# A one-block vision tower on one core: position rows from the host, the class token's gate and up in four column groups, and the last store on another queue

## The edit

The host lays out the position table and the bias as two full tiles, and GpSimd adds them; the load moves to SyncE's queue behind the third input chunk. One warm-up product fewer is made. The class token is kept in all 128 partitions, and its gate and up use 4 groups of 32 output rows, 2 products deep, instead of one group of 8 rows, 8 products deep. Its transposes go to bank 7 instead of bank 6. ScalarE issues the last store. Several operations change their places in the lists of the engines.

```diff
-PW = 32
-CR = IC
+QR = 32
+QC = IC * QR // P
-WARM = 8
+WARM = 7
...
-        pw_sb = sb("pw_sb", [PW, P + C])
+        pw_sb = sb("pw_sb", [P, 2, C])
...
-        xq_cls = sb("xq_cls", [P, CC, 2 * CR - 1], BF16)
-        g_diag = sb("g_diag", [CR, CR])
+        xq_cls = sb("xq_cls", [P, CC, 2 * QR - 1], BF16)
+        g_diag = sb("g_diag", [P, P])
...
         # SyncE: loads
                 sp.dma_start(xw_sb[:, c, :], xw[c]).then_inc(ld_x[c], 16)
+                if c == 2:
+                    sp.dma_start(pw_sb[:, :, :], pw).then_inc(ld_pw, 16)
...
             sp.dma_start(wo_sb[:, :, :, :], wo).then_inc(ld_wo, 16)
+            sp.dma_start(h_sb[1:P, 0, :], cls_tok[1:P, :]).then_inc(ld_copies, 16)
...
-            for k, t in enumerate(ORDER):
+            for k, t in enumerate(ORDER[:-1]):
...
         # TensorE: gate_up of the class token
-                        for m in range(CR):
+                        for m in range(QC):
                             for c in range(CC):
-                                col = c * INNER + m * P
-                                last = nc.tensor.matmul(bank[2 + i][0:CR, 0:P], xq_cls[:, c, CR - 1 - m:2 * CR - 1 - m],
-                                                        tern[name][:, col:col + P],
-                                                        start=m == 0 and c == 0, stop=m == CR - 1 and c == CC - 1)
+                                for q in range(P // QR):
+                                    col = c * INNER + (q * QC + m) * P
+                                    last = nc.tensor.matmul(bank[2 + i][q * QR:(q + 1) * QR, 0:P],
+                                                            xq_cls[:, c, QR - 1 - m:2 * QR - 1 - m],
+                                                            tern[name][:, col:col + P],
+                                                            start=m == 0 and c == 0, stop=m == QC - 1 and c == CC - 1)
...
         # transpose_g2 of the class token
+                    pe.wait_ge(h1_ready, TILES + 1)
-                    nc.tensor.transpose(bankb[6][:, 0:CR], g2q[0:CR, k % 2, 0:P], eyeb[0:CR, 0:CR])\
+                    nc.tensor.transpose(bankb[7][:, 0:P], g2q[:, k % 2, 0:P], eyeb[:, :])\
...
-                if c == 1:
-                    pe.wait_ge(ld_pw, 16)
-                    nc.tensor.matmul(bank[7][:, 0:C], pw_sb[:, 0:P], pw_sb[:, P:P + C],
-                                     start=True, stop=True).then_inc(pos_psum, 1)
...
             attend_out(1, (wm_ready, 1))
+            mix(2)
             scores(3)
-            mix(2)
             scores(4)
+            transpose_xq(0, (proj_read, 9))
             attend_out(2, (h1_ready, 2))
-            transpose_xq(0, (proj_read, 9))
             transpose_probs(3, (pT_ready, 2))
             gate_up(0)
+            mix(3)
+            transpose_xq(1, (sg_ready, 1))
             transpose_probs(4, (pT_ready, 3))
-            transpose_xq(1, (sg_ready, 1))
-            mix(3)
             gate_up(1)
             attend_out(3, (h1_ready, 3))
             transpose_xq(2, (sg_ready, 3))
             mix(4)
             gate_up(2)
+            transpose_g2(0, (pT_ready, 4))
             attend_out(4, (h1_ready, 4))
             spread_largest(2)
             transpose_xq(3, (sg_ready, 5))
-            transpose_g2(0, (pT_ready, 4))
+            transpose_g2(1, (g2T_ready, 2))
+            down(0, (oT_ready, 8))
             gate_up(3)
-            down(0, (oT_ready, 8))
             transpose_xq(4, (sg_ready, 7))
-            transpose_g2(1, (g2T_ready, 2))
             gate_up(4)
+            transpose_g2(2, (h1_ready, 5))
             down(1, (oT_ready, 8))
-            transpose_g2(2, (g2T_ready, 4))
-            transpose_g2(3, (g2T_ready, 6))
+            transpose_g2(3, (g2T_ready, 4))
             down(2, (h1_ready, 5))
...
         # VectorE: the list
+            sum_exps(2)
+            clip(0, 0)
             rotate(8)
-            sum_exps(2)
             rotate(9)
-            clip(0, 0)
-            clip(0, 1)
             norm2(0)
             mask_scores(3)
             mask_scores(4)
+            clip(0, 1)
             clip(1, 0)
+            clip(1, 1)
             sum_exps(3)
             sum_exps(4)
-            clip(1, 1)
             norm2(1)
             gate_product(0)
             norm2(2)
             product_scale(0)
-            clip(2, 0)
             gate_product(1)
-            product_scale(1)
-            clip(2, 1)
             norm2(3)
             gate_product(2)
+            product_scale(1)
+            clip(2, 0)
             largest_of_class(2)
+            clip(2, 1)
             product_scale(2)
...
         # ScalarE: the list
-            act.dma_start(pw_sb[:, :], pw).then_inc(ld_pw, 16)
-            act.dma_start(h_sb[0:CR, 0, :], cls_tok).then_inc(ld_cls, 16)
+            act.dma_start(h_sb[0:1, 0, :], cls_tok[0:1, :]).then_inc(ld_cls, 16)
             act.dma_start(eyef[:, :], eye_f).then_inc(ld_eyef, 16)
-            act.wait_ge(pos_psum, 1)
-            nc.scalar.copy(posb[:, :], bank[7][:, 0:C]).then_inc(posb_ready, 1)
...
             lift_weights(0, 0)
+            lift_weights(0, 1)
+            exps(2)
+            copy_pT(1)
             round_weights(0, 0)
-            copy_pT(1)
-            exps(2)
-            lift_weights(0, 1)
             copy_oT(1)
             round_weights(0, 1)
             lift_weights(1, 0)
+            copy_pT(2)
             lift_weights(1, 1)
-            copy_pT(2)
             round_weights(1, 0)
+            copy_oT(2)
             round_weights(1, 1)
-            copy_oT(2)
             lift_weights(2, 0)
             exps(3)
+            copy_xqT(0)
             exps(4)
             nc.scalar.activation(ahead[:, :], mask_sb[:, 0:1], ACT.Silu)
-            copy_xqT(0)
             copy_pT(3)
             silu(0)
-            lift_weights(2, 1)
+            round_weights(2, 0)
             copy_xqT(1)
             copy_oT(3)
             silu(1)
-            round_weights(2, 0)
             copy_pT(4)
+            lift_weights(2, 1)
             lift_product(0)
             copy_xqT(2)
             round_weights(2, 1)
             copy_oT(4)
             silu(2)
+            copy_g2T(0)
             lift_product(1)
             copy_xqT(3)
-            copy_g2T(0)
             silu(3)
+            copy_xqT(4)
             lift_product(2)
-            copy_xqT(4)
             copy_g2T(1)
             silu(4)
+            copy_g2T(2)
             lift_product(3)
-            copy_g2T(2)
             copy_g2T(3)
...
+            act.wait_ge(out_ready, TILES + 1)
+            act.dma_start(out[(ORDER[TILES] - 1) * TI:ORDER[TILES] * TI, 1:S, :], o_sb[:, ORDER[TILES], :])\
+                .then_inc(last_stored, 16)
...
         # GpSimd
+            pool.wait_ge(ld_pw, 16)
+            nc.gpsimd.tensor_tensor(posb[:, :], pw_sb[:, 0, :], pw_sb[:, 1, :], ALU.add).then_inc(posb_ready, 1)
...
             shift(1)
+            normalise(1)
             shift(2)
-            normalise(1)
+            normalise(2)
             combine(7)
             combine(8)
-            normalise(2)
             combine(9)
```

More of the change, by code:

```diff
@@ L136, in build @@
         pp = sb("pp", [P, 2, PAIRS, 2, D])
-        vT = sb("vT", [P, 2, CR])
+        vT = sb("vT", [P, 2, P])
         smax = sb("smax", [P, TILES, PAIRS * G])
@@ L164, in build @@
         ld_x = [sem(f"ld_x{c}") for c in range(FC)]
+        ld_copies = sem("ld_copies")
         ld_wvk, ld_wo, ld_gate, ld_up, ld_down = (sem(n) for n in (
@@ L169, in build @@
         vb_loaded = [sem(f"vb_loaded{h}") for h in range(3)]
-        stored = sem("stored")
+        stored, last_stored = sem("stored"), sem("last_stored")
         const_ready, kb_zero, vb_zero = sem("const_ready"), sem("kb_zero"), sem("vb_zero")
@@ L177, in build @@
         var_ready, rstd_ready, y_ready = sem("var_ready"), sem("rstd_ready"), sem("y_ready")
-        shift_ready, pos_psum, posb_ready = sem("shift_ready"), sem("pos_psum"), sem("posb_ready")
+        shift_ready, posb_ready = sem("shift_ready"), sem("posb_ready")
         yT_psum, yT_ready, yT_lo_ready = sem("yT_psum"), sem("yT_ready"), sem("yT_lo_ready")
@@ L216, in rows @@
             return 1 if t == 0 else P
-        def copies(t):
-            return CR if t == 0 else P
         def tcols(t):
@@ L276, in _ @@
                     sp.dma_start(out[(t - 1) * TI:t * TI, 1:S, :], o_sb[:, t, :]).then_inc(stored, 16)
-            sp.wait_ge(stored, 16 * (TILES + 1))
+            sp.wait_ge(stored, 16 * TILES)
+            sp.wait_ge(last_stored, 16)
         @block.tensor
@@ L295, in values @@
                     pe.wait_ge(v_ready, t - 1)
-                if t == 1:
-                    pe.wait_ge(posb_ready, 1)
                 if t == 0:
@@ L392, in attend_out @@
                     for gp in range(2):
-                        last = nc.tensor.matmul(bank[7][0:CR, 0:C], vT[:, gp, :], wo_sum[:, gp, :],
```

(47 more changed lines are left out.)

## The program it belongs to

```python
# x (32, 3, 64, 64); 16 patches of 768 values per image; C = 256
h = einsum('bnf,of->bno', patches, W) + b + pos_emb        # 512 patch rows
h = concatenate([broadcast(cls_tok), h], axis=1)           # 17 rows per image
# attention: 16 query heads, 4 key/value heads of 64, rotary, causal
n = layernorm(h)
q, k, v = rope(n @ Wq), rope(n @ Wk), n @ Wv
h = h + softmax(mask(q @ k.T / 8)) @ v @ Wo
# gate and up to 1024, down to 256; inputs rounded to 8 bits per row, weights to -1, 0, 1 by their mean
m = layernorm(h)
h = h + bitlinear(silu(bitlinear(m, w_gate)) * bitlinear(m, w_up), w_down)
```

## The kernel as it stood

| | before |
|---|---|
| times of 3 runs | 93.1, 93.82, 107.39 us; median 93.82 us |
| the profiled execution: time / span | 93.38 us / 91.4 us |
| busy share PE, DVE, ACT, POOL | 88%, 70%, 67%, 48% |
| DMA | 10.05 MB |
| granted TensorE clock, mean | 0.993 |

### One profiled run, no edit

The page is one execution under the profiler, slowest core; times in us unless marked ns, Lnnn a source line. Parts: engine busy times, 40 slices in busy tenths (PEclk is TensorE's granted clock), DMA queues, the critical chain, the costliest instruction groups (busy, mean ns, idle before and its releaser), DMA issues.

```text
span 91.4 us, 2257 instructions
## 1 busy us (share of the span) xinstructions
PE 80.3 (88%) x850; PEld 66.2 (72%) x853; DVE 63.5 (70%) x181; ACT 61.4 (67%) x99; POOL 43.8 (48%) x60
## 2 busy tenths in 40 slices
PE   5999999999999999996999996989999886948900
PEld 5986786499999969985879883758798544436600
DVE  0021049751999999899218988989998788999910
ACT  0500482666199999797999878999992194976600
POOL 7909955789649964779603265030508031040000
PEclk9999999999999999999999999999999999999997
DMA  1899999999201104600000000000000000200152
GB/s 38 320 392 417 409 407 430 416 420 404 91 0 61 54 18 94 141 6 7 0 0 7 0 0 0 7 0 0 0 7 0 0 0 7 57 0 0 19 85 83
DMA packets 5773, 10.05 MB, mean 110 GB/s; under 512 B 2874, under 2 KB 4099, under 8 KB 5251
## 3 DMA queue, kind: packets, MB, share of 16 engines
q1 hardware_dynamic: 5554, 9.79, 29.4%
q10 hardware_dynamic: 208, 0.12, 0.6%
HBM read 8.83 MB, written 1.08 MB: 109 GB/s over the span
## 4 chain that ended last, share of the span: by engine, by line
DVE 36%; PE 27%; POOL 18%; issue 9%; ACT 4%; POOLq 1%; DVEq 0%
POOL qr L1197 11%; PE bank L498 8%; PE bank L505 4%; POOL rstd L1181 4%; DVE q L778 4%; PE bank L399 4%; DVE rs L655 4%; DVE g L754 3%; DVE stats L713 2%; POOL sc L1205 2%; PE bank L489 2%; DVE h_sb L832 2%; PE bank L289 2%; DVE h_sb L701 2%; PE bank L334 2%
## 5 line engine op out<-in xcount | busy, mean ns | idle before, releaser
L1181 POOL TENSOR_TENSOR rstd<-rstd,mhalf 128x1 f32<-128x1 f32 (+3 forms) x10 | 6.5, 648 | 20.1 <-DVE rstd L715 14.9
L399 PE MATMUL bank<-wo_sb,oT 128*128 128x256 f32 x64 | 14.7, 382 | 0.0
L399 PEld LDWEIGHTS bank<-wo_sb,oT 128*128 128x128 f32 x64 | 11.9, 190 | 1.8 <-DVE h_sb L701 0.2
L498 PE MATMUL bank<-xw_sb 128*128 128x256 f32 x48 | 11.3, 384 | 0.0
L498 PEld LDWEIGHTS bank<-xw_sb 128*128 128x128 f32 x48 | 8.9, 194 | 1.4 <-issue 0.3
L1197 POOL TENSOR_TENSOR qr<-rc,rs 128x256 f32<-128x256 f32 x8 | 7.4, 925 | 4.5 <-DVE rs L655 4.5
L1235 POOL TENSOR_SCALAR g2q<-rc 128x512 bf16<-128x512 f32 x6 | 3.7, 622 | 8.6 <-ACT rc L1057 8.5
L655 DVE TENSOR_TENSOR rc<-bank,tab_sb 128x512 f32<-128x512 f32 x10 | 6.7, 670 | 0.1
L655 DVE TENSOR_TENSOR rs<-bank,tab_sb 128x512 f32<-128x512 f32 x10 | 6.8, 678 | 0.0
L973 ACT COPY kb<-kr 32x544 f32<-32x544 f32 x8 | 5.3, 664 | 2.0 <-DVE kr L871 1.9
L334 PE MATMUL bank<-yT_hi,wq_hi 128*128 128x256 f32 x32 | 6.5, 284 | 0.0
(11 more groups left out here) (156 smaller groups left out, 208.8 us busy)
## 6 DMA issues: line engine op xcount, KB each, us to landing
xw_sb<-in_xw SPq DMA_DIRECT2D x6, 384.0 KB, 5.0
wq_sb<-in_wq SPq DMA_DIRECT2D x2, 512.0 KB, 8.2
raw_gate<-in_w_gate SPq DMA_DIRECT2D x1, 1024.0 KB, 10.3
raw_up<-in_w_up SPq DMA_DIRECT2D x1, 1024.0 KB, 12.2
raw_down<-in_w_down SPq DMA_DIRECT2D x1, 1024.0 KB, 14.2
wo_sb<-in_wo SPq DMA_DIRECT2D x1, 1024.0 KB, 16.3
wvk_sb<-in_wvk SPq DMA_DIRECT2D x1, 512.0 KB, 7.0
v_scratch<-v_sb SPq DMA_DIRECT2D x4, 128.0 KB
```

The lines of the kernel that those rows point to most:

```text
L399: last = nc.tensor.matmul(bank[7][:, 0:C], oT[:, t % 2, k // R, k % R, :], wo_sb[:, k // R, k % R, :], start=k == 0, stop=k == 2 * R - 1)
L498: last = nc.tensor.matmul(bank[t - 1][:, 0:C], xw_sb[:, c, tcols(t)], xw_sb[:, c, TOK:TOK + C], start=c == 0, stop=c == FC - 1)
L1181: nc.gpsimd.tensor_tensor(rstd[0:n, t, i, 1 + i:2 + 2 * i], rstd[0:n, t, i, 0:1 + i], mhalf[0:n, 0:1 + i], ALU.pow).then_inc(done, 1)
```

## Measured

Change in run time: -0.89%.

| | before | after |
|---|---|---|
| median, range | 94.0 us, 93.1 to 107.39 (20 runs) | 92.89 us, 92.09 to 93.59 (20 runs) |
| ratio to before, 95% interval | | 0.9911, 0.9886 to 0.9936 |
| the profiled execution: time / span | 93.38 / 91.4 us | 92.55 / 90.6 us |
| DMA | 10.05 MB | 10.38 MB |

The account below looks back on a forecast made before the run. No single limit: a chain set by TensorE at the start, GpSimd and TensorE in the middle, VectorE from about 54 us. 1.0 + 0.5 + 0.3 + 0.4 = 2.2 us off 93.4 us gives 91.2 us, range 89.5 to 93.2.

Parts of the forecast that it names:

- within 2%: Whole kernel: time within 2% of before, chance 0.39; faster by over 2% had 0.55, slower by over 2% 0.06.
- The start: Start, on TensorE: one warm-up less and no position product bring the embedding forward; 1.0 us counted along the chain.
- the step that failed: Start: larger position load goes behind the third chunk; TensorE works off chunks more slowly than they arrive, so no wait.
- The 1.1 us: Start: embedding comes 1.1 us forward without one warm-up (0.47 us) and the position product (0.62 us), if the first chunk landed.
- The attention: Middle: VectorE waits 2.29 us for the first tile's attention output; reordered copies give back about 0.5 us.
- The class token's four column groups: Middle: four groups may halve gate (1.06 us) and up (about the same); VectorE is behind there, so 0.3 us.
- The last store: End: addition ends at 87.23 us, SyncE starts the issue about 87.62 us; ScalarE's own queue saves 0.4 us.
- The way to slower: Fourth tile: VectorE waits 1.65 us for transposes and down product, and the start gives nothing: 94.6 us.

## Looking back

### Why the forecast had the right sign and was far too large

The kernel became 0.84 us faster (ratio 0.9911, 0.9886 to 0.9936) where 2.2 us were forecast. The 92.89 us lie inside the stated range of 89.5 to 93.2 us, near its upper end, and "within 2%", to which 0.39 was given, came true.

The gain comes from three things of like size: the new order on GpSimd and VectorE in the first half of the attention, the shorter start, and the class token's four column groups. With the old order of these two engines put back alone the kernel took 93.3 us, 0.9964 of the kernel before: 0.50 us of the gain. With the start put back alone (eight warm-up products, the position rows by a TensorE product, their small load) it took 93.42 us, 0.996: 0.46 us. With the class token in one group it took 93.4 us, 0.9949: 0.36 us.

The main cause of the shortfall is the start: of the 1.0 us that were counted there 0.46 us reached the end, because the larger position load holds back the value and key weights, and these the first tile's transpose; with 16 KB loaded instead of 256 KB the kernel took 0.65 us less. The 0.4 us for the last store did not come at all, and clips that were not in the sum cost about 0.26 us. Each of these differences is uncertain by 0.4 to 0.6 us; that they are read as they are rests on the traces as well.

- **The start, forecast 1.0 us: mis-sized, it measured 0.46 us.** One warm-up product and the position product were expected to bring the embedding 1.1 us forward, and most of that was to travel on; the larger position load was judged only by whether TensorE would wait for the input chunks. So its cost was put at nothing, by looking at the wrong reader: the step that failed. The 256 KB stand in the queue ahead of the value and key weights, which land at 11.8 us instead of about 10.65 us. ScalarE and GpSimd split these weights, and GpSimd's half of the split stands in its list ahead of the first tile's reciprocal root. In the traces of five kernels with the full load the first tile's transpose is 3.51 to 3.52 us behind the start of the split, whether the first addition of a tile was at 11.47 or at 12.30 us; in three without it, it is 3.12 us behind that addition. The 1.1 us themselves were right: in one trace 1.09 us were there at the first addition, and 0.37 us of it were left at the transpose (15.31 instead of 15.68 us). Where TensorE's pace changed late (last section), the addition came late too and the load cost only 0.08 to 0.16 us; so its share differs from one execution to the next. With 16 KB loaded instead of 256 KB, the other positions left out, the kernel took 92.22 us, 0.9842 of the kernel before, 0.65 us faster than the changed one; the intervals overlap, so the size is rough. What the warm-up product and the position product gave was not measured apart.
- **The attention, forecast 0.5 us: right in size by luck, it measured 0.50 us, but not by the mechanism named.** The forecast gave the 0.5 us to reordered copies, which are ScalarE's. With the orders of GpSimd and VectorE put back and the copies left in their new places, the first attention output was added 0.25 us earlier than in the kernel before, and 0.30 us of lead had been there at the first transpose: the copies alone gave nothing. With the new orders GpSimd has the second tile's probabilities 1.4 us sooner, TensorE starts the first attention output 0.58 us sooner, and the lead holds to the end.
- **The class token's four column groups, forecast 0.3 us: right in size, it measured 0.36 us** (with one group 93.4 us, 0.9949). On TensorE they save 1.95 - 0.64 = 1.31 us. The reasoning, that VectorE and not TensorE is behind there, holds for most of it; the rest shows because with one group VectorE waits 0.96 us for a product that stands further down TensorE's list, and loses 0.49 us in that stretch of the trace.
- **The last store, forecast 0.4 us by issuing it on ScalarE's queue: wrong, it gained nothing.** SyncE's queue was indeed busy when the last addition ended. But with the store put back on it the kernel took 92.75 us, 0.9894, and the span ended 4.31 us after the last addition, against 4.28 us with ScalarE's queue and 4.17 us in the kernel before. The earlier issue did not end the transfer earlier. The traces show two stores in flight beside it; that these hold it up is argued, not shown. The Trainium skill, "DMA: Bandwidth & Descriptors", section "Issuing engines are not separate DMA queues", says that a second issuing engine saves only the time to initiate a transfer; the traces agree, with 0.45 us sooner issued and nothing sooner landed.
- **Not in the sum: the moved clips.** One of VectorE's clips of the gate weights left a wait of 2.29 us, where it cost nothing, for a stretch without rest. The lead over the kernel before fell from 0.75 us at the first norm to 0.42 us at the second. With the clips put back the second norm came 0.36 us earlier and the kernel took 92.62 us, 0.9883: 0.26 us less, within the interval.
- **The way to slower did not happen.** The forecast feared 1.65 us if VectorE had to wait for the transposes and the down product that now stand ahead of the fourth tile's gate and up. These began at 73.04 us, 73.48 before, and VectorE went from the preceding addition straight to their product.

Put together, with the store's 0.0017 x 94.0 = 0.16 us by which its run was faster than the changed kernel, 0.46 + 0.50 + 0.36 - 0.26 - 0.16 = 0.90 us, against 0.84 us measured. With terms as uncertain as these the agreement is in part luck, and it does not exclude another part of half a microsecond: the other operations that changed places on TensorE and ScalarE, and the transposes' other bank, were not put back alone.

### What to carry to other kernels

A load that gets larger is paid for by what is queued behind it, not only by its own reader: follow every later transfer to the operation that waits for it, and look at what else stands behind that operation in its engine's list. When operations are moved in a list, ask of each one whether it leaves a wait, where it was free, or goes into a stretch without waits. A store issued sooner is worth something only if the transfer, and not just the issue, ends sooner.

### What the runs showed of the hardware

TensorE's pace at the start changes at another time in each profiled execution. In all eight traces it begins its warm-up at 1.03 us, and works without a stop from there. Weight loads of 128x128 take some 333 ns at first and 190 ns later; the change lay between about 4.0 and 7.2 us. The granted clock reads 1.00 throughout this stretch, in every trace, so the change is not in the record of the clock; that these are the lower (1.2 GHz) and then the upper (2.4 GHz) of its two levels is inferred from the durations alone. Groups of weight loads, line by line (count | busy us, mean ns | idle before): the kernel before from 4.8 to 5.6 us, and then the changed kernel from 4.4 to 5.6 us:

```profile
L498 PEld LDWEIGHTS bank<-xw_sb 128*128 128x128 f32 x5 | 1.0, 198 | 0.1
```

```profile
L500 PEld LDWEIGHTS bank<-xw_sb 128*128 128x128 f32 x4 | 1.3, 334 | 0.3
```

Between the kernel before (change at 4.4 to 4.8 us) and the changed kernel with the old start put back (6.8 to 7.2 us), which run the same TensorE products up to there, the first addition of a tile moved by 1.14 us, more than the whole change was worth. The number of warm-up products does not set it: the earliest change and a late one both had seven. The Trainium skill, "TensorE: Matmul & The Clock Gate", "Part 1: The HAM clock gate", says that the gate is not reset when a kernel starts, so that the change varies from run to run, by 500 ns to either side; the traces agree that it varies, but over some 3 us, from about 4.0 to 7.2 us. Why it varies no run shows. The comparison of two single traces at the start of a short kernel is therefore to be made from one event to a later one (the transpose 3.12 us behind the addition, say), and not by clock times alone.

For the class token's gate and up, four column groups of 32 rows took 0.64 us for 32 products of 128 columns, and one group of 8 rows 1.95 us before: 3.0 times. The Trainium skill, "TensorEngine Tiling (Array Packing)", section "Theoretical Speedup", gives up to 4 times for a dimension of at most 32; the trace stays below it.
